# A two-layer graph kernel: the attention row si by DMA over a DRAM scratch row in place of TensorE transposes

## The diff under test

SyncE writes the si column of u0 (128 partitions x 4) to a row of 512 in DRAM, waits for that, and reads the row back to all 128 partitions of si_row. Both Exp read si_row in SBUF instead of the PSUM bank SI. The four transposes and their bank are gone. In TensorE's steady order the w0s part of xw tile 3 goes ahead of ty1 and its w12 part stays behind it; VectorE makes u0 of all four tiles and sj_slope ahead of the h sums, and y2_lo of tile 3 stays where xw_steps(3) was. SyncE now begins at step -2, and in each step the two DMAs stand between the load of x and the store of the output, which the load of adj follows. h takes y1's buffer, with one wait more ahead of y1 of tile 0.

```diff
@@ -78,6 +78,8 @@
         xw1 = sb("xw1", [P, T, D])
         y2_hi = sb("y2_hi", [P, T, E], f32r)
         y2_lo = sb("y2_lo", [P, T, D], f32r)
+        si_row = sb("si_row", [P, N])
+        si_rows = nc.dram_tensor("si_rows", (2, N), f32, kind="Internal").ap()
         sj_slope = sb("sj_slope", [P, T])
         alpha = sb("alpha", [P, T, N])
         e2 = sb("e2", [P, 2, N])
@@ -88,7 +90,7 @@
         y1_lo = sb("y1_lo", [P, T, D], f32r)
         sum0 = sb("sum0", [P, T])
         inv0 = sb("inv0", [P, T])
-        h = sb("h", [P, 2, D])
+        h = y1
         x1 = sb("x1", [P, T, D])
         x1_bv = sb("x1_bv", [P, T, D])
         x1t_hi = sb("x1t_hi", [P, C, N], f32r)
@@ -147,7 +149,6 @@
         TY2 = [ps[3], ps[4], ps[5], ps[7]]
         XW12 = [ps[6], ps[1], ps[3], ps[4]]
         XW0S = [ps[0], ps[2], ps[7], ps[5]]
-        SI = ps[7]
         TY1 = [ps[6], ps[0], ps[1], ps[2]]
         PV = [ps[3], ps[6], ps[4], ps[5]]
         X1T = [ps[0], ps[1]]
@@ -180,7 +181,8 @@
         w1_hi_made, w1_split, setup_step = sem("w1_hi_made"), sem("w1_split"), sem("setup_step")
         ones_made = sem("ones_made")
 
-        w12_done, w0s_done, si_done = sem("w12_done"), sem("w0s_done"), sem("si_done")
+        w12_done, w0s_done = sem("w12_done"), sem("w0s_done")
+        si_parked, si_spread = sem("si_parked"), sem("si_spread")
         ty2_done, ty1_done, pv_done = sem("ty2_done"), sem("ty1_done"), sem("pv_done")
         scores_done, x1t_done = sem("scores_done"), sem("x1t_done")
         g_done, v_done = sem("g_done"), sem("v_done")
@@ -245,6 +247,13 @@
                 if self.pair is None:
                     return n
                 return self.value(("loads", n), lambda: self.pair * 16 + n)
+
+            def graphs_in(self, k):
+
+                n = 16 * (self.it + k + 1)
+                if self.pair is None:
+                    return n
+                return self.value(("graphs_in", n), lambda: self.pair * 32 + n)
 
             def stores(self, k):
 
@@ -320,12 +329,23 @@
             load_adj(1, 1)
             load_x(1, 1)
 
+            def spread_si(at):
+                column = u0[:, at.slot(2), :, D + 1:D + 2].rearrange("p t o -> p (t o)")
+                parked = si_rows[at.slot(2):at.slot(2) + 1, :]
+                wait(sp, sj_slope_ready, at.done(2))
+                with nc.allow_non_contiguous_dma(reason="one column of a tile"):
+                    sp.dma_start(parked.rearrange("o (t p) -> p (o t)", p=P), column).then_inc(si_parked, 16)
+                wait(sp, si_parked, at.graphs_in(2))
+                sp.dma_start(si_row[:, :], parked.to_broadcast([P, N])).then_inc(si_spread, 16)
+
             def step(at):
                 if at.live(0) and at.live(2):
                     wait(sp, xt_lo_ready, at.done(0))
                     load_xt(at.slot(2), at.graph(2))
                     wait(sp, r_ready, at.tile(0, T - 1))
                     load_x(at.slot(2), at.graph(2))
+                if at.live(2):
+                    spread_si(at)
                 if at.is_step(B):
                     rows = out[B - 1].rearrange("(p t) d -> p t d", t=T)
                     for half in range(2):
@@ -340,7 +360,7 @@
                     wait(sp, p_ready, at.tile(0, T - 1))
                     load_adj(at.slot(2), at.graph(2))
 
-            steps(sp, step, 0)
+            steps(sp, step, -2)
             sp.wait_ge(out_stored, 16 * (B + 1))
 
 
@@ -411,6 +431,7 @@
                 for t in tiles:
                     if at.is_step(-1):
                         if t == 0:
+                            wait(pe, u0_ready, at.done(1))
                             wait(pe, y2_lo_ready, at.tile(1, 1))
                         elif t == 2:
                             wait(pe, y2_lo_ready, at.tile(2, 0))
@@ -437,14 +458,6 @@
                     if "w0s" in parts:
                         last0s.then_inc(w0s_done, 1)
 
-            def si_rows(at):
-
-                wait(pe, u0_ready, at.done(2))
-                for t in range(T):
-                    column = u0[:, at.slot(2), t, D + 1:D + 2]
-                    last = pe.transpose(SI[:, nodes(t)], column.to_broadcast([P, P]), ident[:, :])
-                last.then_inc(si_done, T)
-
             def ty1(at, t, sources=range(T)):
                 def y1_tile(j):
                     wait(pe, y1_lo_ready, at.tile(1, j))
@@ -484,6 +497,7 @@
             def x1_transposes(at):
                 wait(pe, h_ready, at.done(1))
                 if at.is_step(-1):
+                    pe.wait_ge(consts_made, 4)
                     wait(pe, y2_lo_ready, at.tile(2, 2))
                 for c in range(C):
                     for t in range(T):
@@ -535,11 +549,11 @@
                 scores(at)
                 ty2(at)
                 xw(at, (0, 1, 2))
+                xw(at, (3,), ("w0s",))
                 for t in range(T):
                     ty1(at, t)
-                xw(at, (3,))
+                xw(at, (3,), ("w12",))
                 pv(at, 0)
-                si_rows(at)
                 pv(at, 1)
                 x1_transposes(at)
                 pv(at, 2)
@@ -552,8 +566,6 @@
                 xw(at, (0, 1), ("w12",))
                 xw(at, range(T), ("w0s",))
                 xw(at, (2,), ("w12",))
-                pe.wait_ge(consts_made, 4)
-                si_rows(at)
                 xw(at, (3,), ("w12",))
 
             def layer1_weights(at):
@@ -675,15 +686,15 @@
 
                     if at.live(2):
                         if t == 0:
-                            wait(act, si_done, at.done(2))
+                            wait(act, si_spread, at.graphs_in(2))
                             wait(act, sj_slope_ready, at.done(2))
                         wait(act, alpha_lo_ready, at.tile(1, t))
-                        act.activation(alpha[:, t, :], SI[:, :], ACT.Exp, bias=u0[:, s2, t, D:D + 1])
+                        act.activation(alpha[:, t, :], si_row[:, :], ACT.Exp, bias=u0[:, s2, t, D:D + 1])
                         if t < 2:
                             wait(act, max_ready, at.tile(1, t + 2))
                         else:
                             wait(act, max_ready, at.tile(2, t - 2))
-                        act.activation(e2[:, t % 2, :], SI[:, :], ACT.Exp, scale=NEG_SLOPE,
+                        act.activation(e2[:, t % 2, :], si_row[:, :], ACT.Exp, scale=NEG_SLOPE,
                                        bias=sj_slope[:, t:t + 1]).then_inc(exps_ready, 1)
 
                 if at.live(0):
@@ -813,6 +824,8 @@
                     wait(dve, xw1_ready, at.tile(1, t))
                     other, k = (t - 2, 1) if t >= 2 else (t + 2, 0)
                     wait(dve, y1_lo_ready, at.tile(k, other))
+                    if t == 0:
+                        wait(dve, r_ready, at.done(0))
                     dve.scalar_tensor_tensor(y1[:, t % 2, :], TY2[t][:, 0:D], inv0[:, t:t + 1], xw1[:, t, :],
                                              ALU.mult, ALU.add).then_inc(y1_ready, 1)
 
@@ -851,8 +864,14 @@
                     for t in range(T):
                         u0_tile(at, t)
                     sj_slopes(at)
+                elif at.is_step(-1):
+                    xw_steps(at, (0, 1))
                 elif at.live(2):
-                    xw_steps(at, (0, 1) if at.is_step(-1) else (0, 1, 2))
+                    for t in range(T):
+                        u0_tile(at, t)
+                        if t < T - 1:
+                            y2_lo_tile(at, t)
+                    sj_slopes(at)
 
                 def a_max(t):
                     if at.live(2):
@@ -959,7 +978,7 @@
                     mean_var0(3)
                     norm0(1)
                     if at.live(0) and at.live(2):
-                        xw_steps(at, (3,))
+                        y2_lo_tile(at, 3)
                     norm0(2)
                     norm0(3)
                 inverse1(0)
@@ -1075,6 +1094,7 @@
                 if at.is_step(-1):
                     wait(pool, xt_lo_ready, at.done(1))
                 else:
+                    wait(pool, w12_done, at.done(1))
                     wait(pool, w0s_done, at.done(1))
                 pool.sem_inc(passed, 1)
                 for c in range(C):
```

## The computation

```python
# layer 0
Xw = X @ Wv + bv
sj = Xw @ aw[:d, 0]
si = Xw @ aw[d:, 0]
e = leaky_relu(sj[:, None, :] + si[:, :, None] + ab[0], negative_slope=0.2)
alpha = A * exp(e)
transition = alpha / (sum(alpha, axis=-1, keepdims=True) + 1e-12)
H, Xk = 0, X
for k in range(3):
    H = H + Xk @ Wk[k] + bk[k]
    Xk = einsum('bij,bjd->bid', transition, Xk)
x = layernorm(x + relu(H))
# layer 1
weight = adj * exp((x @ Wq.T + bq) @ (x @ Wk.T + bk).T)
weight = weight / sum(weight, axis=2, keepdims=True)
x = layernorm(x + weight @ (x @ Wv.T + bv))
```

## Where the time went without the edit

| | |
|---|---|
| time, median of 3 runs | 659.08 us (658.74 to 661.06) |
| span of the profiled execution | 659.9 us |
| granted TensorE clock, mean | 0.989 |
| PE busy | 633.5 us (96%) |
| DVE busy | 594.0 us (90%) |
| POOL busy | 378.8 us (57%) |
| ACT busy | 312.0 us (47%) |
| chain that ended last | PE 60%, DVE 19%, issue 10%, POOL 6%, ACT 2%, DMA 1% |
| DMA queue q1 | 12288 packets, 44.97 MB, 18.9% of 16 engines |

### One profiled run, no edit

How to read it: one execution, slowest core, us unless ns; L and a number is a source line. 1 busy time by engine, 2 the same in 40 slices (tenths; PEclk the granted TensorE clock), 3 DMA queues, 4 the chain that set the end, 5 groups by cost and what they waited for, 6 DMA issues and landing times.

```text
span 659.9 us, 12832 instructions
## 1 busy us (share of the span) xinstructions
PE 633.5 (96%) x4240; PEld 576.5 (87%) x4240; DVE 594.0 (90%) x1456; ACT 312.0 (47%) x643; POOL 378.8 (57%) x455
## 2 busy tenths in 40 slices
PE   4898999999999999999999999999999999999995
PEld 3787998989989898998989899898988989899884
DVE  5879999898998989899898989989899898989986
ACT  0426435463554536454453554545355453645524
POOL 2537458294674838568374765828467483843733
PEclk9988999999999999999999999999999999999998
DMA  8500210402204040030403004040220404011001
GB/s 285 185 1 33 97 33 1 160 1 69 93 1 160 0 157 2 30 129 0 159 0 119 39 0 159 0 159 0 76 82 0 159 0 159 0 40 56 9 26 64
DMA packets 12311, 45.25 MB, mean 69 GB/s; under 512 B 1536, under 2 KB 3584, under 8 KB 10240
## 3 DMA queue, kind: packets, MB, share of 16 engines
q1 hardware_dynamic: 12288, 44.97, 18.9%
HBM read 36.57 MB, written 8.39 MB: 68 GB/s over the span
## 4 chain that ended last, share of the span: by engine, by line
PE 60%; DVE 19%; issue 10%; POOL 6%; ACT 2%; DMA 1%; SPq 0%; POOLq 0%; DVEq 0%; ACTq 0%
PE bank L386 33%; PE bank L432 12%; PE bank L434 6%; DVE alpha L860 4%; DVE alpha L867 4%; POOL alpha_lo L1108 3%; POOL alpha_hi L1035 3%; PE bank L370 2%; PE bank L375 2%; PE bank L354 2%; PE bank L371 2%; DVE shared L919 1%; DVE g_lo L998 1%; DVE x1t_lo L730 1%; DMA shared<-in_ab_dram 1%
## 5 line engine op out<-in xcount | busy, mean ns | idle before, releaser
L386 PE MATMUL bank<-y_hi,alpha_hi 128*128 128x256 f32 (+1 forms) x512 | 147.5, 288 | 4.0 <-POOL alpha_lo L1108 2.2
L386 PE MATMUL bank<-y_hi,alpha_lo 128*128 128x256 f32 (+1 forms) x512 | 145.4, 284 | 0.0
L386 PE MATMUL bank<-y_lo,alpha_hi 128*128 128x256 f32 x512 | 145.1, 283 | 0.0
L1052 POOL TENSOR_SCALAR var<-mv 128x2 f32<-128x2 f32 x64 | 18.8, 293 | 166.4 <-DVE mv L897 150.2
L386 PEld LDWEIGHTS bank<-y_hi,alpha_hi 128*128 128x128 f32 x512 | 98.1, 192 | 9.5 <-POOL alpha_lo L1108 6.1
L1108 POOL TENSOR_TENSOR alpha_lo<-alpha,alpha_hi 128x512 fp32r<-128x512 f32 x63 | 101.7, 1614 | 5.3
L386 PEld LDWEIGHTS bank<-y_hi,alpha_lo 128*128 128x128 f32 x512 | 97.9, 191 | 0.6
L386 PEld LDWEIGHTS bank<-y_lo,alpha_hi 128*128 128x128 f32 x512 | 98.2, 192 | 0.0
L1035 POOL TENSOR_SCALAR alpha_hi<-alpha 128x512 fp32r<-128x512 f32 x63 | 53.9, 856 | 50.6 <-DVE alpha L867 50.6
L643 ACT ACTIVATE xw<-bank 128x256 f32<-128x256 f32 x64 | 24.4, 381 | 115.1 <-PE bank L432 108.9
L386 PE MATMUL bank<-v_hi,p_hi 128*128 128x258 f32 x256 | 74.8, 292 | 0.4 <-DVE p_lo L730 0.4
(11 more groups left out here) (120 smaller groups left out, 1872.6 us busy)
## 6 DMA issues: line engine op xcount, KB each, us to landing
adj_sb<-in_adj_t_dram SPq DMA_DIRECT2D x16, 1024.0 KB, 6.1
xt<-in_x_t_dram SPq DMA_DIRECT2D x16, 512.0 KB, 6.8
x_sb<-in_x_dram SPq DMA_DIRECT2D x16, 512.0 KB, 5.0
out_dram<-shared SPq DMA_DIRECT2D x15, 512.0 KB, 3.0
shared<-in_w_all_dram SPq DMA_DIRECT2D x3, 256.0 KB, 4.6
out_dram<-shared SPq DMA_DIRECT2D x2, 256.0 KB, 2.0
x_bv<-in_bk_dram SPq DMA_DIRECT2D x1, 384.0 KB, 7.2
shared<-in_wq_bq_dram SPq DMA_DIRECT2D x1, 257.0 KB, 7.1
```

What stands on the lines that cost most here:

```text
L386: last = pe.matmul(dst[:, 0:y.shape[-1]], a[:, j, nodes(t)], y[:, j, :], start=(j == 0 and n == 0), stop=(j == T - 1 and n == 2))
```

## Timing with the edit

The kernel now needs 23.0% more time.

| | before | changed |
|---|---|---|
| time, median | 659.88 us | 811.66 us (809.01 to 814.16) |
| ratio | | 1.2297 (95% interval 1.2268 to 1.2326) |
| profiled execution: time, span | span 659.9 us | 812.6 us, span 810.7 us |
| granted TensorE clock, mean | 0.989 | 0.929 |
| one steady step, mean of ten | 39.14 us | 48.38 us |

The kernel is 23% slower. The steady step is taken from the start of sj_slope in the sixth graph to that in the sixteenth: (597.38 - 206.03) / 10 before, (735.71 - 251.93) / 10 after.

A forecast was written before the change was run, and what follows sets the result against it. The prediction took one loop of TensorE and VectorE, with GpSimd, to bound the middle of the run. It summed 659 + 9 (moved matmuls) + 10 (opening DMAs) = 678 us and predicted 677 us, range 664 to 690.

The forecast's parts named there:

- The DMAs have some 8 us there and should be hidden: In the 13 to 14 steady graphs, the two DMAs were claimed to fit in some 8 us and cost nothing.
- The four transposes give nothing: After ty1, removing four transposes (0.44 us per graph) was claimed to gain nothing, since TensorE finishing early there simply waits.
- The six matmuls moved ahead of ty1 cost 0.7 us per graph, 9 us in all: Six narrow matmuls of xw tile 3 delay every ty1 and h_sum by 0.7 us; +9 us over 13 to 14 graphs.
- the wait for rstd: VectorE's wait before x1, after ty1, only 0.16 us before; claimed to widen as u0 of tile 3 and sj_slope leave.
- The opening steps cost 10 us: In two opening steps nothing hides the DMAs: perhaps 8 and 5 us, 13 together, some behind weight products, counted as 10.

## Looking back

### Why the prediction failed: the write of the column was priced as a store of long rows

The main cause of the measured 811.66 us is the landing time of one small DMA. Each step writes the 512 values of si to DRAM as 512 runs of 4 bytes side by side; this takes 7.9 to 10.8 us. With 2 KB in 128 runs of 16 bytes the landing was 1.4 us and the kernel took 694.39 us (one run); with 512 runs of 4 bytes set 512 bytes apart it was 1.8 us and 700.23 us (one run). Without the write it took 681.21 us, and without either DMA, the transposes back and the rest of the change kept, 661.74 us.

**"The DMAs have some 8 us there and should be hidden": this step failed.** I had priced two DMAs at 5 us together, from a store whose rows are long and which lands in 2.0 us. The write alone took 9.2 us in one steady step and the read behind it 5.3 us at the median, about 14 us for a gap of 8. Worse, I had looked only at the row's own user. SyncE waits for the write, so the store, the load of adj and the load of x_t come late as well: adj was issued 2.5 us ahead of the last of VectorE's four h sums in a step before, and 5.4 us behind it after.

The late loads are enough by themselves for nearly all of it. With the transposes back, so that Exp had its row in time, and both DMAs still made for nobody, the kernel took 802.52 us, 141 us more than without the DMAs: there the late loads set the pace. VectorE waits for adj, and GpSimd splits x_t ahead of alpha in its fixed order, so TensorE waits for alpha_lo, the low part of alpha, at the other end. In the changed kernel itself GpSimd was through with x_t, and could begin on alpha, 3.8 to 5.5 us after alpha's first tile was done in the 14 steps that have both.

The late row can set the pace as well. With the loads issued ahead of the wait for the write, the kernel took 814.77 us in one run: there VectorE waited nowhere for adj, and GpSimd was through with x_t 1.5 to 2.6 us before alpha came. But the row came 18.1 us after the issue of the write in place of 14.0, so what the late row would cost by itself in the changed kernel stays open.

That SyncE's queue is shared stood in the diff, and x_t had little room even before. In a steady step GpSimd waited 2.11 us for it, split it, and then waited only 0.77 us for alpha:

```profile
325.54 1.61 POOL L1035 TENSOR_SCALAR xt_hi<-xt 128x512 fp32r<-128x512 f32 x2 [2.11 <-DMA xt<-in_x_t_dram]
...
330.56 0.62 POOL L1035 TENSOR_SCALAR alpha_hi<-alpha 128x512 fp32r<-128x512 f32 x1 [0.77 <-DVE alpha L867]
```

The Trainium skill, "DMA: Bandwidth & Descriptors", section "Anatomy of one DMA — SWDGE (gpsimd) path", puts the fixed cost of a DMA issued by GpSimd at about 2.0 us, most of it the write's receipt. The DMAs here are issued by SyncE; the 1.4 and 1.8 us of the two fast writes are near that figure, the 7.9 to 10.8 us of the slow one are not, and the measurement decides. Its section "Why small descriptors are slow (HBM only)" names a fixed overhead for each packet. The kernels with the 512 runs side by side and spaced moved the same number of packets in all (23040 on the DMA queue) and their landings differ by 6 us or more, so that overhead does not explain the difference.

**The four transposes give nothing, since they stand where TensorE waits for others.** Not tried by itself. The run with only the read of the row, which has no transposes, has a steady step of 39.56 us, against 39.31 us with transposes and no DMA, so no gain shows; the read's own cost may hide a small one.

**The six matmuls moved ahead of ty1 cost 0.7 us per graph, 9 us in all: wrong in its size.** I had summed them as a loss in every step. With the new order and no DMAs the kernel took 1.0018 (0.9993 to 1.0043) of the time before, at most 3 us more. One step of each kernel, cut at the fourth h sum and at the last v_lo, a later operation of VectorE:

| | before | new order, no DMAs | changed |
|---|---|---|---|
| fourth h sum to last v_lo | 19.13 us | 18.54 us | 23.93 us |
| last v_lo to next fourth h sum | 20.29 us | 20.99 us | 23.13 us |
| one step | 39.42 us | 39.53 us | 47.06 us |

The 0.7 us is there in the second line, in every steady step (means of ten steps: 20.27 and 21.00 us), and the wait for rstd widened from 0.16 to 0.71 us as I had said. But the first line came 0.6 us shorter (means of ten: 18.84 and 18.26 us). In the steps of the table the multiplication of alpha by adj for tile 0 took 1.12 us, where it had taken 1.63 us. I had taken the lengths of VectorE's operations as fixed; they differ from step to step, and no run shows what sets them.

**The opening steps cost 10 us: much too little.** The Exp of the two opening steps waits 14.7 and 13.4 us for the row. I had estimated 8 and 5. When VectorE makes sj_slope of the third graph, the changed kernel is at 108.04 us and the kernel with the new order and no DMAs at 79.62, so the opening cost 28.4 us. With the read alone it was 13.4 us (92.97). The 13 steps that follow took 9.0 us more each in the changed kernel, and they hold most of the loss.

**TensorE's clock was not in the sum at all.** After a wait of 3.04 us in one steady step TensorE ran at 0.59 of full speed over 4.2 us, and its mean fell from 0.989 to 0.929. How much of the lost time this is was not separated.

### What to carry to other kernels

Price a DMA by the shape of its runs and where they land, and find a trace row with that shape; if there is none, the price is unknown, and a range should say so. Where a queue waits for a DMA, list everything that is issued behind the wait and ask when each is needed: here the value itself could be on time and 141 us were lost through the loads behind it. And moving the wait behind the loads did not help: the loads took 13.8 us in place of 6.1, the row came later still, and the kernel took 814.77 us. Where two late arrivals run side by side, look for what delays both; here that was the landing of the write.

### What the runs showed of the hardware

- Writes of 4 bytes side by side in DRAM: 512 of them land in 7.9 to 10.8 us. 512 bytes apart they land in 1.8 us at the median, and 2 KB in runs of 16 bytes in 1.4 us; only the first write of each of these two kernels, beside the initial loads, took longer (6.5 and 8.4 us). With nothing issued behind it, the slow write is soon through the DMA engines: in the DMA views of the changed kernel the write issued at 446.00 us is active from 446.9 to 447.4 us and nothing more moves until the read is issued at 454.60. For the rest of the landing the engines show nothing; what the time goes into no run shows.
- What is issued behind such a write is held up too: 1 MB of adj, issued 1.6 us after it, took 13.8 us at the median in place of 6.1. For some 6 us of it the DMA engines were busy most of the time while only 0 to 72 GB/s moved.
- The same VectorE multiplication of 128x512, alpha by adj, took 0.68 to 1.67 us in the kernel before; what sets this no run shows. The spread is wide enough to pay back a shift of 0.7 us.
